# Computing two experts per token, with tokens sorted by expert on the chip, in a macaron block

## The edit

Each mixture is worked in five groups of 2, 4, 4, 4 and 2 chunks. For a group the router's logits (in f32) give each token two experts, their gates, and its rank among the tokens of each expert (a matmul with a triangle of ones). From the counts, VectorE makes a table that gives each tile of 256 rows its expert, and the row of each token in its expert's tiles. GpSimd scatters the normalised rows to `xs` in DRAM by indirect DMAs of 128 rows, two per 128 tokens. For each tile, SyncE reads the expert from the table, loads the tile's rows and that expert's weights from DRAM (they no longer stay in SBUF), TensorE transposes the rows, and does the two layers in f32; VectorE adds the bias, and the tile is stored to `ys`. GpSimd gathers two rows per token back, and VectorE adds them with their gates to x, which now stays in SBUF for all chunks. The number of tiles is fixed at its upper bound, 15, 23, 23, 23 and 15 per mixture; unused rows are zeroed at the start. The projections of Q and K are single f32 matmuls. The causal mask of the second pass is added by a matmul into PSUM in place of GpSimd's selection, and the score matmuls of that pass are three of 128 columns per head in place of two. The loop is gone: all steps are written out.

```diff
-F32R = mybir.dt.float32r
+I32 = mybir.dt.int32
+U32 = mybir.dt.uint32
...
+GROUPS = ((0, 2), (2, 6), (6, 10), (10, 14), (14, 16))
+TILE = 256
+TILES = [(2 * (b - a) * CH + E * (TILE - 1)) // TILE for a, b in GROUPS]
+MOST = max(TILES)
+WIDTH = 2 * HID + D + 2
...
+EXPERTS_AT = {(1, 0): (-2.9, -1.7), (1, 1): (-1.1, 0.9), (1, 2): (2.2, 4.9), (1, 3): (6.2, 8.9), (1, 4): (10.2, 12.9),
+              (2, 0): (3.1, 5.9), (2, 1): (7.1, 9.8), (2, 2): (11.1, 13.5), (2, 3): (15.0, 16.6),
+              (2, 4): (17.2, 18.2)}
...
         @block.sync
...
+                if s[0] == "expert_load":
+                    n, f, g, i = s[1:]
+                    if i == 0:
+                        sp.wait_ge(table_done, NTH["table"][f, g])
+                        for c in range(*GROUPS[g]):
+                            at, times = ring_of(f, c)
+                            sp.wait_ge(scattered[at], 16 * 2 * TT * times)
+                    if n >= 3:
+                        sp.wait_ge(r_filled, AT_R["expert_turn", n - 3])
+                        sp.wait_ge(y_added, n - 2)
+                    e = sp.value_load(table[0:1, f - 1, g, i:i + 1], min_val=0, max_val=E - 1)
+                    sp.dma_start(x_e[:, n % 3, :, :], xs_v[2 * (f - 1) + g % 2][i]).then_inc(xe_loaded[n % 3], 16)
+                    sp.dma_start(w_e[:, n % 3, :], wexp[e]).then_inc(we_loaded[n % 3], 16)
+                if s[0] == "expert_store":
+                    n, f, g, i = s[1:]
...
+                    sp.wait_ge(y_added, n + 1)
+                    sp.dma_start(ys_v[2 * (f - 1) + g % 2][i], y_e[:, n % 2, :, :]).then_inc(y_stored[n % 2], 16)
...
         @block.gpsimd
...
-                    if s[0] == "score_exp":
-                        c, v = s[1:]
-                        for u, h, b in pair(v):
-                            pool.wait_ge(exp_done, ph.count(lambda o: 2 * H * (c + o) + u + 1))
-                            hold(pool)
-                            diag = prob[:, h % 8, b, 0:3:2, :]
-                            nc.gpsimd.affine_select(out=diag, in_=diag, compare_op=ALU.is_ge, fill=0.0, base=0,
-                                                    pattern=[[0, 2], [1, P]], channel_multiplier=-1)\
-                                .then_inc(causal_done, 1)
...
+                if s[0] == "scatter":
...
+                    for t in range(TT):
+                        for k in range(2):
+                            at = (c % RB) * TT + t
+                            nc.gpsimd.indirect_dma_start(
+                                out=xs[2 * (f - 1) + g % 2],
+                                out_offset=bass.IndirectOffsetOnAxis(ap=rows_of[:, f - 1, d, k, at:at + 1], axis=0),
+                                in_=r_xn[:, ring_of(f, c)[0], t, :], in_offset=None)\
+                                .then_inc(scattered[ring_of(f, c)[0]], 16)
+                if s[0] == "gather":
...
+                    for m in last_tiles(f, g, 2):
+                        pool.wait_ge(y_stored[m % 2], 16 * (m // 2 + 1))
...
+                            nc.gpsimd.indirect_dma_start(
+                                out=y_g[:, n % 2, t, k, :], out_offset=None, in_=ys[2 * (f - 1) + g % 2][0:TILES[g] * TILE, :],
+                                in_offset=bass.IndirectOffsetOnAxis(ap=rows_of[:, f - 1, d, k, at:at + 1], axis=0))\
+                                .then_inc(gathered[n % 2], 16)
...
         @block.vector
...
-                        for tt in (2 * half, 2 * half + 1):
-                            last = nc.vector.scalar_tensor_tensor(
-                                out=acc[:, k % 2, tt, :], in0=down_ps[:, half, tt % 2, :],
-                                scalar=gates[:, n % 2, tt, e:e + 1], in1=acc[:, k % 2, tt, :],
-                                op0=ALU.mult, op1=ALU.add)
-                        last.then_inc(down_added, 1)
...
+                if s[0] == "expert_down":
+                    n = s[1]
+                    dve.wait_ge(down_filled, n + 1)
+                    if n >= 2:
+                        dve.wait_ge(y_stored[n % 2], 16 * (n // 2))
+                    nc.vector.tensor_tensor(y_e[:, n % 2, :, :], down_ps[:, 0:TILE].rearrange("p (t d) -> p t d", d=D),
+                                            w_e[:, n % 3, 2 * HID:2 * HID + D].unsqueeze(1).broadcast_to(
+                                                [P, TILE // P, D]), ALU.add).then_inc(y_added, 1)
+                if s[0] == "combine":
...
+                    for k in range(2):
...
+                        for t in range(TT):
+                            at = (c % RB) * TT + t
+                            last = nc.vector.scalar_tensor_tensor(
+                                out=xr[:, c, t, :], in0=y_g[:, m % 2, t, k, :],
+                                scalar=gates[:, f - 1, c // RB, k, at:at + 1], in1=xr[:, c, t, :],
+                                op0=ALU.mult, op1=ALU.add)
+                        last.then_inc(combine_step, 1)
...
         @block.tensor
...
+                if s[0] == "expert_turn":
+                    n = s[1]
+                    pe.wait_ge(xe_loaded[n % 3], 16 * (n // 3 + 1))
+                    for t in range(TILE // P):
+                        last = tr(bank_r[:, t * P:(t + 1) * P], x_e[:, n % 3, t, :], id_f[:, :])
+                    last.then_inc(r_filled, 1)
+                if s[0] == "expert_up":
...
+                    for j in range(2):
+                        last = mm(up_ps[:, n % 2, j, :], w_e[:, n % 3, j * P:(j + 1) * P], xt_e[:, n % 2, :],
+                                  start=True, stop=True)
+                    last.then_inc(up_filled, 1)
+                if s[0] == "expert_down":
...
+                    for t in range(TILE // P):
+                        for j in range(2):
+                            last = mm(down_ps[:, t * P:(t + 1) * P], hid[:, n % 2, j, t * P:(t + 1) * P],
+                                      w_e[:, n % 3, HID + j * D:HID + (j + 1) * D], start=j == 0, stop=j == 1)
+                    last.then_inc(down_filled, 1)
...
+                    for u, h, b in pair(v):
+                        mm(score_ps[:, u % 2, 0:3 * P].rearrange("p (s n) -> p s n", n=P)[:, 0:3:2, :], id_b[:, :],
+                           maskt_sb[:, :].unsqueeze(1).broadcast_to([P, 2, P]), start=True, stop=False,
+                           skip_group_check=True)
```

More of the change, by code:

```diff
@@ L161 @@
[L161 to L167, removed]
+ROWS_B = ROWS_A + 3
+GROUPS = ((0, 2), (2, 6), (6, 10), (10, 14), (14, 16))
@@ new lines, with batches @@
+NG = len(GROUPS)
+TILE = 256
+FULL = max(b - a for a, b in GROUPS) * CH // TILE
+TILES = [(2 * (b - a) * CH + E * (TILE - 1)) // TILE for a, b in GROUPS]
+MOST = max(TILES)
+ROWS = MOST * TILE
+WIDTH = 2 * HID + D + 2
+GROUP_OF = [g for g, (a, b) in enumerate(GROUPS) for _ in range(a, b)]
+RB = 2
+RING = 8
+NB = NC // RB
+def batches(g):
+    return range(GROUPS[g][0] // RB, GROUPS[g][1] // RB)
+EXPERTS_AT = {(1, 0): (-2.9, -1.7), (1, 1): (-1.1, 0.9), (1, 2): (2.2, 4.9), (1, 3): (6.2, 8.9), (1, 4): (10.2, 12.9),
+              (2, 0): (3.1, 5.9), (2, 1): (7.1, 9.8), (2, 2): (11.1, 13.5), (2, 3): (15.0, 16.6),
+              (2, 4): (17.2, 18.2)}
@@ new lines, with attention, at @@
+COMBINE_AT |= {(2, c): (13.6 + (c - 6) * 0.6, 14.2 + (c - 6) * 0.6) for c in range(6, 10)}
+COMBINE_AT |= {(2, c): (16.7 + (c - 10) * 0.12, 16.8 + (c - 10) * 0.12) for c in range(10, 14)}
+COMBINE_AT |= {(2, c): (18.4 + (c - 14) * 0.1, 18.5 + (c - 14) * 0.1) for c in range(14, 16)}
+def attention(c):
+    out = []
+    def at(k, place, *step):
+        out.append((c + k / 32 + place / 128, step))
+    at(-14, 2, "ln_stats", c)
+    at(-13, 2, "ln_apply", c)
+    at(-11, 1, "transpose_x", c)
+    at(-10, 2, "project_q", c)
+    at(-9, 2, "project_k", c)
+    at(-8, 2, "project_v", c)
+    for n in range(4):
+        at(-8 + n, 0, "split_k", c, n)
+    at(-4, 1, "write_qk", c)
+    at(-2, 1, "read_qk", c)
+    for p in range(H):
+        at(p, 1, "score_max", c, p)
+    for g in range(2):
+        at(8 + 9 * g, 0, "split_max", c, g)
+        at(10 + 9 * g, 1, "send_max", c, g)
+    places = [(k, place) for k in range(17, 32) for place in range(3)]
+    for v in range(H):
+        k, place = places[v * len(places) // H]
+        at(k, place + 0.5, "score_exp", c, v)
+        if v % 4 == 2 and v > 4:
+            at(k, place + 0.6, "pv", c, v // 4 - 1)
+        if v % 4 == 3 and v > 4:
+            at(k, place + 0.6, "take_pv", c, v // 4 - 1)
+    at(34, 0, "pv", c, 3)
+    at(34, 1, "take_pv", c, 3)
+    for tt in range(TT):
+        at(35 + tt, 2, "normalise", c, tt)
+    at(39, 2, "transpose_o", c)
+    at(40, 2, "project_o", c)
+    return out
@@ new lines, in schedule @@
+def schedule():
+    out = []
+    for c in range(NC):
+        out += attention(c)
+    for (f, d), (first, long) in ROUTE_AT.items():
+        names = []
+        for c in range(RB * d, RB * d + RB):
+            names.append(("route_stats", f, c))
```

(161 more changed lines are left out.)

1412 lines of the change are left out of this document (648 added, 764 removed).

## What the kernel has to compute

```python
def _L0_ffn_ref(x, Wr, br, W1, b1, W2, b2):
    logits = jnp.einsum('btd,de->bte', x, Wr) + br
    topv, topi = jax.lax.top_k(logits, K)                 # K = 2 of E = 8
    sel_mask = jax.nn.one_hot(topi, E, dtype=logits.dtype).sum(-2) > 0
    neg_inf = jnp.finfo(logits.dtype).min
    gates = jax.nn.softmax(jnp.where(sel_mask, logits, neg_inf), axis=-1)
    h = jax.nn.relu(jnp.einsum('btd,edh->bteh', x, W1) + b1)      # D = 128, H = 256
    out = jnp.einsum('bte,bteh,ehd->btd', gates, h, W2)
    return out + jnp.einsum('bte,ed->btd', gates, b2)

x = x + 0.5 * ffn(layernorm(x))
x = x + attn(layernorm(x))      # 16 heads of 8; scores/sqrt(8) - (i - j), causal, softmax
x = x + 0.5 * ffn(layernorm(x))
```

## The kernel as it stood

| | us |
|---|---|
| median of 3 runs | 1522.24 (1521.43 to 1532.85) |
| the profiled execution | 1529.6 |
| its span in the profile | 1527.9 |
| TensorE (PE) busy | 1423.8 (93%) |
| weight loads (PEld) busy | 1067.4 (70%) |
| VectorE (DVE) busy | 1004.2 (66%) |
| ScalarE (ACT) busy | 719.3 (47%) |
| GpSimd (POOL) busy | 351.2 (23%) |
| DMA, mean over the span | 43 GB/s, 65.74 MB |

### Its profile

The page is one execution under the profiler, slowest core; times in us unless marked ns, Lnnn a source line. Parts: engine busy times, 40 slices in busy tenths (PEclk is TensorE's granted clock), DMA queues, the critical chain, the costliest instruction groups (busy, mean ns, idle before and its releaser), DMA issues. The chain is left out here.

```text
span 1527.9 us, 35718 instructions
## 1 busy us (share of the span) xinstructions
PE 1423.8 (93%) x11328; PEld 1067.4 (70%) x11328; DVE 1004.2 (66%) x4571; ACT 719.3 (47%) x1317; POOL 351.2 (23%) x697
## 2 busy tenths in 40 slices
PE   7988899999989998999989999899999999787888
PEld 5856677777767776777767777677777776565667
DVE  4675676858567684866848576585866868473724
ACT  3426264553626455363544636345363644444353
POOL 1205041220403122040320404113050312222120
PEclk9999899999999999999999999999999999988799
DMA  4133104040300404022040400404022030303000
GB/s 121 43 48 75 18 23 77 3 97 3 84 18 23 77 3 92 9 61 39 21 81 3 86 14 27 75 3 91 9 63 37 24 70 3 84 9 84 9 2 15
DMA packets 66787, 65.74 MB, mean 43 GB/s; under 512 B 5016, under 2 KB 62112, under 8 KB 66208
## 3 DMA queue, kind: packets, MB, share of 16 engines
q1 hardware_dynamic: 66592, 63.34, 19.6%
HBM read 33.18 MB, written 29.36 MB: 41 GB/s over the span
## 5 line engine op out<-in xcount | busy, mean ns | idle before, releaser
L895 PE MATMUL down_ps<-w_sb,hid 128*128 128x128 f32 x4096 | 635.5, 293 | 4.8 <-ACT hid L522 4.4
L522 ACT ACTIVATE hid<-up_ps,b_sb 128x512 f32<-128x512 f32 x512 | 351.8, 687 | 546.9 <-PE up_ps L862 538.5
L895 PEld LDWEIGHTS down_ps<-w_sb,hid 128*128 128x128 f32 x4096 | 543.4, 197 | 93.4 <-issue 59.0
L500 POOL TENSOR_SCALAR_AFFINE_SELECT prob<-prob 128x256 f32<-128x256 f32 x512 | 207.1, 423 | 531.9 <-ACT prob L531 531.5
L803 DVE CUSTOM_DVE_ANT_0 score_junk<-score_ps,mask_sb 128x128 bf16<-128x128 f32 x736 | 224.9, 354 | 126.6 <-PE score_ps L962 118.2
L860 PE MATMUL up_ps<-xf_hi,w_hi 128*128 128x512 f32 x512 | 253.1, 494 | 21.9 <-issue 21.2
L639 DVE SCALAR_TENSOR_TENSOR y_out<-down_ps,gates,y_out 128x128 f32<-128x128 f32 x512 | 155.1, 344 | 167.1 <-PE down_ps L895 165.8
L531 ACT ACTIVATE prob<-score_ps 128x384 f32<-128x384 f32 x512 | 222.3, 488 | 56.5 <-PE score_ps L987 53.2
L861 PE MATMUL up_ps<-xf_lo,w_hi 128*128 128x512 f32 x512 | 207.7, 406 | 0.0
L862 PE MATMUL up_ps<-xf_hi,w_lo 128*128 128x512 f32 x512 | 206.8, 404 | 0.0
L639 DVE SCALAR_TENSOR_TENSOR x<-down_ps,gates,x 128x128 f32<-128x128 f32 x512 | 154.7, 344 | 26.2 <-PE down_ps L895 26.2
(11 more groups left out here) (101 smaller groups left out, 1315.4 us busy)
## 6 DMA issues: line engine op xcount, KB each, us to landing
q_st<-zq SPq DMA_DIRECT2D x32, 384.0 KB, 6.2
k_st<-zk SPq DMA_DIRECT2D x32, 384.0 KB, 9.9
zq<-q_part SPq DMA_DIRECT2D x16, 384.0 KB, 2.4
zk<-k_part SPq DMA_DIRECT2D x16, 384.0 KB, 2.6
x_in<-x_dram SPq DMA_DIRECT2D x16, 256.0 KB, 10.5
zq<-q_part SPq DMA_DIRECT2D x16, 256.0 KB, 2.7
zk<-k_part SPq DMA_DIRECT2D x16, 256.0 KB, 2.9
out_dram<-y_out SPq DMA_DIRECT2D x16, 256.0 KB, 2.3
```

The lines of the kernel that those rows point to most:

```text
L500: nc.gpsimd.affine_select(out=diag, in_=diag, compare_op=ALU.is_ge, fill=0.0, base=0, pattern=[[0, 2], [1, P]], channel_multiplier=-1)\
L522: nc.scalar.activation(hid[:, t % 4, :], up_ps[:, t % 2, :], ACT.Relu, bias=b1_sb[:, t:t + 1]).then_inc(up_relued, 1)
L895: last = mm(down_ps[:, half, tt % 2, :], hid[:, (2 * e + j) % 4, tt * P:(tt + 1) * P], w2_sb[:, e, j, :], start=j == 0, stop=j == 1)
```

## Forecast, written ahead of the run

The floor was to move from TensorE to VectorE (910 us) and DMA (about 1000). Sixteen attention periods of some 58 us make 930; with some 230 us of ends standing alone, 1160 us, from 970 to 1390.

## Measured

The edit cost 32.1% of the run time.

The changed kernel takes 2013.88 us (2009.67 to 2019.33) where the kernel before takes 1521.84: a ratio of 1.3213 (of the means of the runs, here and below), 95% interval [1.3144, 1.3282]. The forecast was 1160 us, in a range from 970 to 1390.

The account below looks back on a forecast made before the run.

Parts of the forecast that it names:

- sixteen attention periods of 58 us: Main stretch of the changed kernel: sixteen attention periods of some 58 us each were to make 930 us.
- 230 us of ends: Routing, scattering, tiles and gathering alone before the first and after the last attention period: some 230 us.
- TensorE bounds the kernel: Kernel before: TensorE busy for 1423.8 of 1527.9 us, its middle repeating in periods of about 90 us filled by expert tiles.
- VectorE's forecast 910 us: VectorE's busy time: 1004 loses 310 us of gated adds, gains tile adds, combining and routing, becoming about 910 us.
- TensorE falls by 1303 us to about 430, some 500 with the mask: TensorE's busy time: 1303 us of expert work replaced by 198 tiles at 1.55 us, 307 us in all; TensorE leaves the path.
- the 155 ns of one record: Expert tiles on TensorE: 155 ns taken as the busy time of one 128x128 f32 matmul, giving 1.55 us per tile.
- DMA at about 1000 us of full use: DMA traffic grows from 63 MB to about 226 MB, 1070 us at 212 GB/s; floor about 1000 us.
- Slower only if GpSimd's 512 transfers cost 2.7 us each and fill the span: GpSimd's queue: 144 + 1382 = 1526 us, about 1600 with the ends; slower by over 1% had chance 0.11.

## Looking back

### Why the prediction was wrong

The main cause: in the kernel before, the whole of the expert work was worth only 169 us of time. With its up and down matmuls, relu and gated adds taken out, it still took 1355.2 us, against 1523.8 with them. So with this attention and this order of steps, computing fewer experts could not be expected to bring it below about 1355, and the change paid 659 us for what could save 169. By runs that take its parts away one after the other, 2013.9 = 1355.2 (attention and routing of the kernel before) + 154 (the changed kernel's own routing, sorting and DRAM trips, and what else it does otherwise) + 180 (rows moved by 512 indirect transfers in place of 128 plain ones) + 325 (the tiles' layers and weights, taken out with six buffers for rows in place of three). With the last two taken away in the other order they are 194 and 311.

The forecast of 1160 us was sixteen attention periods of 58 us and 230 us of ends. Measured, the sixteen periods took 98.6 us each (1577) and the ends 440. Without any experts the kernel before had periods of 77.6 us; the changed kernel had 79.2 with its tiles only copied and plain transfers, 84.4 with the indirect transfers back, and 98.6 with the layers back too.

- **"TensorE bounds the kernel", since it is busy for 93% of the span, so that a chunk's attention takes some 58 us once the expert matmuls are gone: the step that failed.** TensorE was the busiest engine, but the path beside it was nearly as long. A chunk's maxima, exponentials and trip through DRAM follow each other; without experts a chunk's maxima took 31 us, its exponentials 38 and the way to the next chunk 9, a period of about 78 us, where the kernel before had 86. The expert matmuls filled waits that were there anyway: without them no engine was busy for more than 56% of the span, and TensorE's score matmuls waited 100.0 us for the reader of the maxima, 97.6 for the exponentials and 104.9 for K. The forecast gives no source for its 58 us; VectorE's forecast 910 us shared among 16 chunks would be 57, and such a share leaves these hand-overs out. VectorE was busy for 756.5 us in the changed kernel and not for 910, so the floor was not there either.

- **TensorE falls by 1303 us to about 430, some 500 with the mask: wrong twice.** It stayed busy for 1177 us. Each f32 matmul of the layers stands as two records in the trace: 1584 records of the down layer for 198 tiles are eight per tile, where the code has four. (In the kernel before it is the same: the eight down matmuls per tile named there are the records of four.) The forecast took the 155 ns of one record for a matmul and priced four, so the tiles' matmuls took 616 us (269.5 + 258.0 + 88.8) and not 307. And busy times of groups that overlap can't be subtracted: 1423.8 - 1303 left 121 us for all else, but with the experts taken out TensorE was busy for 759 us. A part of that is the clock: the mean granted clock went from 0.961 to 0.634, and a score matmul from 261 to 345 ns. The tiles' layers and weights together cost 325 us of time; how much of it comes from matmuls at twice the forecast price was not tried.

- **DMA at about 1000 us of full use: too dear, and not full.** 224 MB on the two queues took 41% of the span, 825 us of the engines. The transfers of 512-byte rows were not dearer per byte, as the forecast had thought: 33.59 MB at 6.1% and 190.41 MB at 34.8% both come to some 272 GB/s, against 212 in the kernel before. With the weights loaded for three tiles only, a third of SyncE's bytes gone, the kernel took 1997.5 us in place of 2013.9.

- **Slower only if GpSimd's 512 transfers cost 2.7 us each and fill the span: the right engine, judged by the wrong sum.** They cost 1.26 us each (0.96 busy and 0.30 before the next), 645 us beside 144 of other work, and GpSimd was busy for 31% of the span. It delayed the end by where they stand in its list: 16 transfers make 20 us in which the next thing on the list waits. GpSimd also splits K into three bf16 parts before K goes out to DRAM; scatters in front of that split held K back for up to 31 us. TensorE waited 219.8 us for K in all; with the split moved to VectorE 144.6 remained, and the kernel took 1963.2 us: the gaps between passes shrank by 79 us, but two passes then met rows not yet scattered. In the tail, gathers, scatters and gathers ran for 60 us end to end while TensorE had next to nothing to do. With the same bytes moved by a quarter as many instructions, plain in place of indirect, the kernel took 1820.3 us.

- **Ends that stand alone, 230 us: too short.** Head and tail were 251 and 189 us (88 and 59 before). Each has a row of routing, 20 us of scatters, tiles at 3.0 us each in a chain (up, relu, down) and 20 us of gathers, and each step waits for the whole of the one before: the tiles for all scatters of their group, the gathers for its last tiles. The tiles' layers and weights made up 109 us of the two ends, where all eight experts of the kernel before made up 35.

Left open: how much of the 154 us is the mask matmul, how much the written-out list in place of the loop, and what the clock costs by itself; none of these was tried alone. The written-out list moved no more instruction traffic (1.23 + 0.63 MB, against 1.61 + 0.79 before). Open too is how much of the 180 us goes by the number of GpSimd's transfers and how much by their kind.

### What to carry to other kernels

Before work is cut from the busiest engine, take it out altogether in a trial run: here 1303 us of busy time at 93% were worth 169 us, and that run would have shown, before anything was built, how little any scheme for fewer experts could save in this order of steps. An in-order engine is to be judged by what stands behind each of its instructions and not by its share of the span: GpSimd was busy for 31% of it, yet 194 us went when its indirect transfers, which stood in rows of 16 in front of steps that others waited for, became a quarter as many plain ones with the same bytes. A third fewer bytes on SyncE's queue was worth 16 us.

### What the runs showed of the hardware

- An indirect transfer of 128 rows of 512 bytes took GpSimd 0.94 us (gather) or 0.96 us (scatter) in the median, and the next one started 0.30 us later, so 1.26 us apart with nothing to wait for; a plain transfer of 512 such rows took 0.75 to 0.77 us, and two of them followed each other without the 0.30 (1.59 us for both). So the plain one occupied GpSimd for less time with four times the rows.
- An indirect scatter landed 2.2 us after its issue at best, 2.3 in the median. The Trainium skill, "DMA: Bandwidth & Descriptors", section "Anatomy of one DMA — SWDGE (gpsimd) path", gives 2.0 us plus the bytes over 436,000 per us, an estimate of 2.15 us for 65,536 bytes; the trace agrees. For the plain transfers of 262,144 bytes the same formula makes an estimate of 2.6 us, and there the trace differs: 2.8 us at best and 4.0 in the median.
- TensorE's granted clock was 0.50, the lower of its two levels (1.2 GHz of 2.4), in the windows of the tail where it had no matmul, and 0.90 in the window of tiles between them. In the kernel before without experts, at 56% busy, the mean was 0.634.
